# A vision tower on one core: wider projection, mixer groups of four, a new order in attention, and products that nothing reads

## The diff under test

- The projection of a window is two products of 98 columns in one PSUM bank, where it was four of 49 in two banks.
- TensorE's program has the attention products and the norms' first slot ahead of the values; norm units, roots, offsets and copies move between slots, on ScalarE, VectorE and GpSimd too.
- `idle_products` puts matmuls whose output nothing reads on TensorE: four of 256 columns early in each attention and four at its end, seven of 448 at the mixer's end, five of 448 at the router's end.
- The mixer's SiLUs come in groups of four, its two forcing operations are one of twice the width, and GpSimd takes the finished units one step earlier.

```diff
--- before.py
+++ after.py
@@ -75,6 +75,12 @@
     if isinstance(value, int) and value <= 0:
         return
     eng.wait_ge(sem, value)
+
+
+def idle_products(nc, n, out, weights, moving):
+
+    for _ in range(n):
+        nc.tensor.matmul(out, weights, moving, start=True, stop=True)
 
 
 def load_ln_exp(nc):
@@ -415,7 +421,7 @@
         ps_o = pb("ps_o", [P, 512])
         OUT = slice(0, 4 * TOK)
         DENOMINATORS = [16 + r % 16 for r in range(32)]
-        SCORES, PROJ = slice(0, 2 * QH * TOK), slice(2 * QH * TOK, 2 * QH * TOK + TOK)
+        SCORES, PROJ = slice(0, 2 * QH * TOK), slice(2 * QH * TOK, 2 * QH * TOK + PAIR)
         FIRST_HALF, SECOND_HALF = slice(0, HALF), slice(HALF, 2 * HALF)
 
         eps_set = sem("eps_set")
@@ -464,9 +470,7 @@
                     pe.wait_ge(biased, min(s + 4, U))
                     wait(pe, x_ready, s)
                     for i in range(2):
-                        for f in range(2):
-                            x = 2 * i + f
-                            last = nc.tensor.matmul(ps_s[C * i:C * i + C, f, PROJ], wt(b, "pT"), oT[s % 2][:, x * TOK:(x + 1) * TOK], start=True, stop=True)
+                        last = nc.tensor.matmul(ps_s[C * i:C * i + C, 0, PROJ], wt(b, "pT"), oT[s % 2][:, i * PAIR:(i + 1) * PAIR], start=True, stop=True)
                     last.then_inc(p_ps, 1)
 
                 def values(s):
@@ -554,17 +558,20 @@
                 for s in range(FIRST, LAST):
                     if live(s):
                         scores(s)
-                    if live(s - 1):
-                        values(s - 1)
                     if live(s - 2):
                         attend(s - 2)
                     norms(s, 0)
+                    if live(s - 1):
+                        values(s - 1)
                     if live(s - 3):
                         project(s - 3)
                     if live(s - 1):
                         transpose_probs(s - 1)
                     norms(s, 1)
                     norms(s, 2)
+                    if s == 2 - NW // 2:
+                        idle_products(nc, 4, ps_v[:, 0:HID], con("centre"), wt(b, "w1T"))
+                idle_products(nc, 4, ps_v[:, 0:HID], con("centre"), wt(b, "w1T"))
 
             @block.scalar
             def _(act):
@@ -628,10 +635,10 @@
                     behind(s - 1, 1)
                     roots(s - 1, 1)
                     behind(s - 1, 2)
-                    roots(s - 1, 2)
                     if live(s - 1):
                         exponential(s - 1)
                     behind(s, 0)
+                    roots(s - 1, 2)
                     if live(s - 2):
                         inverse_denominators(s - 2)
                     roots(s, 0)
@@ -695,7 +702,7 @@
                     dve.wait_ge(p_ps, s + 1)
                     dve.wait_ge(offset_added, 2 * (r + 1))
                     image = X[:, 0:CLS].rearrange("p (f y x) -> p f y x", f=2, x=SIDE)
-                    own = ps_s[:, :, PROJ].rearrange("p f (y x) -> p f y x", x=WS)
+                    own = ps_s[:, 0, PROJ].rearrange("p (f y x) -> p f y x", f=2, x=WS)
                     for y, y0, ny in window_pieces(b, r):
                         for x, x0, nx in column_pieces(b, c):
                             dst = image[:, :, y:y + ny, x:x + nx]
@@ -706,9 +713,9 @@
                     place_norms(s - 1, 0)
                     if live(s):
                         add_bias(s)
+                    place_norms(s - 1, 1)
                     if live(s - 2):
                         spread_denominators(s - 2)
-                    place_norms(s - 1, 1)
                     place_norms(s - 1, 2)
                     if live(s):
                         maxima(s)
@@ -761,14 +768,14 @@
 
                 for s in range(FIRST, LAST):
                     doubles(s - 2, 0)
-                    doubles(s - 2, 1)
                     if live(s + 1):
                         spread_queries_keys(s + 1)
-                    offsets(s - 3, 1)
-                    offsets(s - 1, 0)
+                    doubles(s - 2, 1)
+                    doubles(s - 2, 2)
+                    offsets(s - 1, 1)
                     if live(s):
                         shift(s)
-                    doubles(s - 2, 2)
+                    offsets(s - 1, 0)
 
 
 class NormPlan:
@@ -778,7 +785,7 @@
 
 
     Unit = namedtuple("Unit", "n which row half made")
-    INSIDE = {(1, 0): ((0, 1), (1, 0), (2, 0)), (1, 1): ((3, 0), (4, 0), (5, 0)), (2, 0): ((5, 1), (6, 0), None), (2, 1): ((7, 0), (7, 1), None)}
+    INSIDE = {(1, 0): ((0, 2), (1, 0), (2, 1)), (1, 1): ((3, 1), (4, 0), (5, 0)), (2, 0): ((5, 1), (6, 0), None), (2, 1): ((7, 0), (7, 2), None)}
     AHEAD = {0: ((4, 0), (5, 0), (6, 0)), 1: ((4, 1), (5, 1), (6, 1))}
     BEHIND = {0: ((3, 2), (4, 1), None), 1: ((4, 0), (5, 0), None)}
 
@@ -1107,12 +1114,12 @@
         UNITS = NCH + 1
         LAST = UNITS - 1
         PER = NCH // 2
-        GROUP = 6
+        GROUP = 4
         eps = sb("eps", [P, 1])
         ones = sb("ones", [P, CH])
         sq, lnv = ([sb(f"{nm}{i}", [P, CH]) for i in range(2)] for nm in ("sq", "lnv"))
         rstd = [sb(f"rstd{i}", [P, CH]) for i in range(2)]
-        drive = [[sb(f"drive{i}_{c}", [P, CH]) for c in range(2)] for i in range(2)]
+        drive = [sb(f"drive{i}", [P, 2, CH]) for i in range(2)]
         turned = [[sb(f"turned{i}_{c}", [P, CH]) for c in range(2)] for i in range(2)]
         state, part = sb("state", [P, 2, 2]), sb("part", [P, 2, 2])
         act = [sb(f"act{i}", [P, CH]) for i in range(GROUP)]
@@ -1192,6 +1199,8 @@
                         product(j)
                 for j in rest:
                     product(j)
+                pe.wait_ge(ln_ready, UNITS)
+                idle_products(nc, 7, ps_n[0][:, 0:CH], tw("DBD"), u_cols[:, 0:CH])
 
             @block.scalar
             def _(sc):
@@ -1282,8 +1291,7 @@
                     at, n = unit(k)
                     dve.wait_ge(b_ps, k + 1)
                     wait(dve, summed, 2 * (k - 2))
-                    for c in range(2):
-                        stt(drive[k % 2][c][:], ps_b[k % 2][:, 0:n], tw("bB"), powers.lead[:, c, :], ALU.add, ALU.mult).then_inc(forced, 1)
+                    stt(drive[k % 2][:], ps_b[k % 2][:, 0:n].unsqueeze(1).to_broadcast([P, 2, n]), tw("bB"), powers.lead[:], ALU.add, ALU.mult).then_inc(forced, 2)
 
                 def running_sum(k, c):
                     f, p = (k - 1) % 2, k % 2
@@ -1292,8 +1300,8 @@
                         dve.wait_ge(state_ready, max(2, 2 * k - 2))
                     else:
                         wait(dve, cz_ready, k - 1)
-                    dve.wait_ge(forced, 2 * k + c + 1)
-                    nc.vector.tensor_tensor_scan(turned[p][c][:], ones[:], drive[p][c][:], state[:, c, f:f + 1], ALU.mult, ALU.add).then_inc(summed, 1)
+                    dve.wait_ge(forced, 2 * k + 2)
+                    nc.vector.tensor_tensor_scan(turned[p][c][:], ones[:], drive[p][:, c, :], state[:, c, f:f + 1], ALU.mult, ALU.add).then_inc(summed, 1)
 
                 def hold(k):
                     at, n = unit(k)
@@ -1353,10 +1361,10 @@
                     for i in (2 * k, 2 * k + 1):
                         if i < UNITS:
                             add_u(i)
-                    if k > 10:
-                        leave(order[2 * (k - 11)])
-                        leave(order[2 * (k - 11) + 1])
-                for j in order[2 * (UNITS - 11):grouped]:
+                    if k > 9:
+                        leave(order[2 * (k - 10)])
+                        leave(order[2 * (k - 10) + 1])
+                for j in order[2 * (UNITS - 10):grouped]:
                     leave(j)
 
 
@@ -1379,6 +1387,7 @@
         prod1, prod2 = sb("prod1", [P, 8, E]), sb("prod2", [P, 2, 2 * E])
         both = sb("both", [P, 2, 2 * 2 * E])
         ps = ctx.enter_context(nc.psum_tensor("route_ps", [P, 512], F32))
+        ps_idle = ctx.enter_context(nc.psum_tensor("route_ps_idle", [P, 512], F32))
         made, by_pe, by_act, by_pool = sem("made"), sem("by_pe"), sem("by_act"), sem("by_pool")
         spread_ready = sem("spread_ready")
         with nc.Block() as block:
@@ -1392,6 +1401,7 @@
                 for g in range(2):
                     last = nc.tensor.matmul(ps[:, g * 64:(g + 1) * 64], tw(f"pick{g}"), both[:].rearrange("p a b -> p (a b)"), start=True, stop=True)
                 last.then_inc(by_pe, 1)
+                idle_products(nc, 5, ps_idle[:, 0:CH], tw("all_ones"), ew1[:, 0:CH])
 
             @block.scalar
             def _(act):
```

## The program it belongs to

```python
def _swin_block(x, p, shift, rpi, amask):          # 8 heads of 8, windows of 7x7 tokens, twice: shift 0 and 3
    shortcut = x
    h = _layernorm(x, p['n1g'], p['n1b']).reshape(B, H, W, C)
    ...
    qkv = (xw @ p['qkv_w'].T + p['qkv_b'])...
    attn = jnp.einsum('bhnd,bhmd->bhnm', q * SCALE, k) + rpb (+ amask)
    attn = jax.nn.softmax(attn, axis=-1)
    o = jnp.einsum('bhnm,bhmd->bhnd', attn, v)...
    o = o @ p['proj_w'].T + p['proj_b']
    x = shortcut + h.reshape(B, H * W, C)
    y = _layernorm(x, p['n2g'], p['n2b'])
    y = jax.nn.gelu(y @ p['w1'].T + p['b1'], approximate=False)
    return x + y @ p['w2'].T + p['b2']

# mixer, over the sequence of 3137 tokens
Bu = u @ W_B.T + b_B
x_new = s * x - dt*s*a * z + dt*s*Bu
z_new = dt*s * x + s * z + dt*dt*s*Bu
x = gelu(z_t @ W_C.T + b_C + u @ W_D.T + b_D)
out = x * sigmoid(x) + u

# experts: one choice of two of eight experts for each image, from the mean of its tokens
logits = mean(x) @ Wr + br;  softmax;  capacity scale;  softmax;  top 2;  softmax
h = gelu(x @ W1[e] + b1[e]);  y = h @ W2[e] + b2[e];  out = layernorm(sum_e w_e * y + x)

h = tokens(x);  h = concat([cls_tok, h])
h = h + mixer(layernorm(h))
h = h + experts(layernorm(h))
```

## The kernel as it stood

| what | value |
|---|---|
| median of three runs | 918.51 us |
| profiled execution, its own time | 921.08 us |
| its span | 919.2 us |
| TensorE matmul busy | 820.9 us (89%) |
| ScalarE busy | 673.9 us (73%) |
| VectorE busy | 627.8 us (68%) |
| GpSimd busy | 505.5 us (55%) |
| mean granted TensorE clock | 0.944 |

### One profiled run, no edit

How to read it: one execution, slowest core, us unless ns; L and a number is a source line. 1 busy time by engine, 2 the same in 40 slices (tenths; PEclk the granted TensorE clock), 3 DMA queues, 4 the chain that set the end, 5 groups by cost and what they waited for, 6 DMA issues and landing times. The chain is left out here.

```text
span 919.2 us, 27928 instructions
## 1 busy us (share of the span) xinstructions
PE 820.9 (89%) x11050; PEld 496.7 (54%) x11050; DVE 627.8 (68%) x1406; ACT 673.9 (73%) x1324; POOL 505.5 (55%) x577
## 2 busy tenths in 40 slices
PE   6789999999999799899999999987998779747996
PEld 2257777777777433577777777764333344323342
DVE  3648888888888312388888888885124997778448
ACT  4567888888887665578888888877665757654677
POOL 5068877887787000588788778872741858100000
PEclk9989999999999799599999999998898989777999
DMA  3000000000000000000000000000100000000003
GB/s 105 1 2 2 3 3 2 4 3 3 3 2 2 1 1 1 2 2 4 3 3 3 4 2 3 4 2 2 56 0 1 0 1 0 0 0 1 1 21 121
DMA packets 4072, 8.67 MB, mean 9 GB/s; under 512 B 834, under 2 KB 3112, under 8 KB 3944
## 3 DMA queue, kind: packets, MB, share of 16 engines
q1 hardware_dynamic: 3944, 6.90, 2.3%
HBM read 3.68 MB, written 3.21 MB: 7 GB/s over the span
## 5 line engine op out<-in xcount | busy, mean ns | idle before, releaser
L755 POOL TENSOR_TENSOR at_prob<-at_prob,at_mx 98x784 f32<-98x784 f32 x128 | 192.2, 1502 | 98.1 <-DVE at_mx L667 96.8
L662 DVE TENSOR_TENSOR at_prob<-at_ps_s,table 98x784 f32<-98x784 f32 x128 | 124.1, 969 | 38.2 <-PE at_ps_s L457 38.1
L457 PE MATMUL at_ps_s<-k_bd,q_bd 64*98 64x196 f32 x1024 | 119.8, 353 | 8.5 <-DVE X L702 4.2
L667 DVE TENSOR_REDUCE at_mx<-at_prob 98x16 f32<-98x784 f32 x128 | 122.5, 957 | 0.1
L577 ACT ACTIVATE at_prob<-at_prob 98x784 f32<-98x784 f32 x128 | 109.0, 852 | 18.1 <-POOL at_prob L755 17.9
L488 PE MATMUL at_ps_t<-common,at_prob 98*98 98x98 f32 x1024 | 114.0, 255 | 6.0 <-ACT at_prob L577 6.0
L582 ACT ACTIVATE at_probT<-at_ps_t 98x784 f32<-98x784 f32 x128 | 104.2, 814 | 7.4 <-PE at_ps_t L488 6.0
L733 POOL TENSOR_TENSOR k_bd<-at_k_sb,common 128x392 f32<-128x392 f32 x128 | 109.0, 852 | 0.0
L488 PEld LDWEIGHTS at_ps_t<-common,at_prob 98*98 98x98 f32 x1024 | 88.1, 128 | 15.7 <-ACT at_prob L577 8.5
L457 PEld LDWEIGHTS at_ps_s<-k_bd,q_bd 64*98 64x98 f32 x1024 | 77.6, 165 | 34.2 <-issue 18.3
L739 POOL TENSOR_SCALAR X<-X,folded_pb 128x392 f32<-128x392 f32 (+2 forms) x34 | 40.9, 1206 | 90.5 <-PE at_ps_t L523 90.5
(11 more groups left out here) (212 smaller groups left out, 1499.4 us busy)
## 6 DMA issues: line engine op xcount, KB each, us to landing
out<-res SPq DMA_DIRECT2D x14, 224.0 KB, 2.0
block_w<-in_blocks SPq DMA_DIRECT2D x2, 485.5 KB, 4.6
pat<-in_patches SPq DMA_DIRECT2D x12, 56.0 KB, 2.9
ew<-in_ew SPq DMA_DIRECT2D x1, 512.0 KB, 4.1
tail_w<-in_tail_w SPq DMA_DIRECT2D x1, 475.5 KB, 3.2
table<-in_biases SPq DMA_DIRECT2D x2, 150.1 KB
ew<-in_ew SPq DMA_DIRECT2D x1, 256.0 KB, 4.3
common<-in_common SPq DMA_DIRECT2D x1, 204.0 KB, 2.8
```

Source lines behind the costliest of these rows:

```text
L457: last = nc.tensor.matmul(ps_s[0:PAIR, h, f * QH * TOK:(f + 1) * QH * TOK], q_bd[s % 2][r, f, :, :].rearrange("p i q -> p (i q)"), k_bd[s ...
L662: nc.vector.tensor_tensor(prob[s % 2][:], ps_s[0:PAIR, :, SCORES].rearrange("p h (f x) -> p h f x", f=2), own, ALU.add).then_inc(biased, 1)
L667: nc.vector.reduce_max(mx[s % 2][:], prob[s % 2][:].rearrange("p h f (j k) -> p (h f j) k", k=TOK), AX.X).then_inc(max_ready, 1)
L755: nc.gpsimd.tensor_tensor(scored, scored, mx[s % 2][:].unsqueeze(2).to_broadcast([PAIR, 2 * NH, TOK]), ALU.subtract).then_inc(shifted, 1)
```

## On the chip

New time over old: 0.9903, so faster.

The changed kernel takes 909.95 us (median of four runs, 907.91 to 911.91) against 918.63 us: a ratio of 0.9903, with a 95% interval from 0.9875 to 0.9931. It is 8.7 us faster, where the prediction said 16. The profiled execution took 911.91 us.

A forecast was written before the change was run, and what follows sets the result against it. The prediction took TensorE to bound both attentions; gains of 10 (attentions) + 4 (clock at attention starts) + 2 (clock at later stages) + 3 (mixer) = 19 us, counted as 16, gave 902.5 us, range 890 to 913.

The forecast's parts named there:

- TensorE sets the pace: Both attentions: TensorE, busy 22.57 of 23.0 us, was taken to bound a window of 3.83 us.
- 10 us of net gain: Both attentions: the projection's 15 us less 5 us given back for waiting on ScalarE's copy.
- a projection's 15: Attention windows: half the projection instructions, 0.37 to about 0.25 us, saving 0.12 us in each of 128 windows, 15 us.
- an order's loss of 5: Attention windows without a norm product between: TensorE waits a little for ScalarE's copy of transposed probabilities, costing 5 us.
- The 6 us of the clock: Products that nothing reads: 3 us at second attention, 1 at first, 2 ahead of channel norm, experts and MLPs.
- the mixer's 3 us: Mixer: 2 us from groups of four and earlier last VectorE operations, 1 us from one forcing operation for two.
- the 3 us that were taken off it: Whole kernel: the gains summed to 19 us, of which only 16 were counted.
- The way to the other side: Attentions: 0.3 us copy wait in all 128 windows costs 38 us, kernel about 932 us; slower by over 0.5%: 0.08.

## Afterwards

### Why the prediction was right in its direction and twice too large

**The main cause: the new order in the attentions, which a wider projection then sharpens.** In the new order TensorE makes the attention products ahead of the values, and the other engines' norm work, copies and offsets move with it; the wider projection is two products of 98 columns instead of four of 49. The kernel before with these two and nothing else of the change took 907.62 us against 918.45 us (ratio 0.9876). With the projection alone it took 918.05 us (0.9988, interval to 1.0006). The changed kernel with only the old order put back took 916.68 us, and with only the old projection 914.88 us, against 909.95 us. So the order with the new projection is worth about 10 us, the projection on the old order nothing that can be measured, and on the new one 5 us.

**"TensorE sets the pace" was the step that failed.** The prediction took every 0.12 us off TensorE's work for 0.12 us off the window, since the engine was busy 22.57 us of 23.0 us. But matmul ends are modelled, and the engine had waits between instructions. In an attention's last seven windows, which have fewer norm products among them, a loop set the pace before: scores, values and attention products on TensorE, then shuffle, maxima and residual addition in VectorE's fixed order, then the next scores, which waited 0.34 us for the addition. It took 3.63 us a window; with the wider projection alone 3.62 us, and the wait grew to 0.40 us. In the full rows of eight windows that projection left a row at 31.44 us (31.42 before, which is 3.93 us a window and not the prediction's 3.83), while the idle time of TensorE's weight loads ahead of scores and transposes grew by 4.4 us in 190 us. The Trainium skill's page "Perfetto Trace Analysis", in "Tensor Engine Instruction (MATMUL, LD_WEIGHTS)", says that the profiler estimates the end of a matmul instead of observing it. The trace agrees: the scores' piece before is given 0.91 us from 286.97 us, and the values' begins at 287.81 us, 0.84 us later.

**The new order was priced as a loss and was the gain.** The forecast took 5 us off for TensorE's wait for ScalarE's copy of the transposed probabilities. That wait came: 8.2 us of idle weight loads in 190 us, where 2.1 us stood before. But with the attention products ahead of the values, the denominators are there when VectorE comes for them, and the values' 0.61 us leave the loop, which then takes 3.39 us instead of 3.63 us a window; the last seven windows went from 26.08 to 24.70 us. Full rows went from 31.42 to 31.19 us. With the order but four products of 49 columns, they take 31.53 to 31.61 us, so there TensorE sets the pace, and the projection's 0.05 us count: eight times 0.05 is 0.4 us a row. (With these four products TensorE is busy 186.9 of 190 us, and the full rows are 0.1 us slower than in the old order: there the order pays only together with the projection.) The waits that had to be read were those of the other engines: VectorE waited 15.6 us in 190 us for the inverse denominators before and 3.4 us after, while its wait for the scores rose from 9.5 to 28.7 us. The order was tried as a whole, with what it moves on all four engines; which move carries how much of the full rows stays open.

**The projection was mis-sized.** It was taken from 0.37 us down to 0.25 us, 15 us in 128 windows. It measures 0.32 us: the columns that stream are the same, and only 0.05 us go with half the instructions. That is 6.4 us in 128 windows, of which 4.9 us were found with the new order and 0.4 us, within the noise, on the old one.

**The products that nothing reads were expected to give 6 us and give nothing.** Without them the changed kernel took 908.13 us (ratio 0.9885 against 0.9903, overlapping intervals). The clock's side came as forecast: over the 23 us behind the second attention's start it is 0.79, and without the products 0.70; at the first MLP TensorE works at 2.4 GHz from the start, where the kernel before was at 1.2 GHz, behind 8 us in which its matmuls were busy 4.1 us. What failed is the price. The second attention's start was to give 3 us and the first's 1 us. Compared with the kernel without the products, the scores of the second attention are 0.7 us shorter (241.2 against 241.9 us) and those of the first 0.6 us longer. The MLPs gain 1.4 and 1.5 us and the channel norm 0.8 us. But the four products of 256 columns delay the norm work at the attentions' heads by 1.8 and 1.3 us, and the MLPs by 1.2 and 1.1 us, and the router takes 0.6 us more (1.8 us in two other kernels that keep the products). The slow start of the second attention, 0.55 before, was in part the luck of one trace: with nothing but the projection changed, the clock there is 0.70, and the scores take 245.8 us instead of 248.0 us.

The experts show why a faster start need not help. Their second products need weights that VectorE picks, and in all eight traces the first of them starts 6.3 us after the stage's first product, at either clock. These are the waits of the changed kernel from 820 to 832 us (total us, times, longest):

```profile
PEld ex_ps_y L1537 <- DVE w_sel L1567: 2.5, 1, 2.5
...
PE ex_ps_y L1537 <- DVE w_sel L1567: 1.7, 1, 1.7
```

Behind that wait the clock fell in this trace, as the stretches show (the last numbers are clock, DMA share and GB/s):

```profile
828.00:830.00 2.00, 1.98 (x8) 0.48 (x8) 0.00 (x0) 0.00 (x0) 0.00 (x0) 0.80 0.00 0
830.00:832.00 2.00, 2.00 (x8) 1.12 (x8) 1.82 (x7) 0.00 (x0) 0.00 (x0) 0.50 0.00 0
```

The stage took 54.2 us there and 52.5 us without the products. That loss can't be put down to the products: with them and the old projection the wait was the same 2.5 us, the clock didn't fall, and the stage took 52.5 us, as it did in the two other kernels that keep them. So the products gave the experts nothing, and the 1.6 us are what this one trace shows.

**The mixer was expected to give 3 us and gives about 1, within the noise.** With it put back the kernel took 910.85 us against 909.95 us (ratios 0.9919 and 0.9903, overlapping intervals), and its stage 91.0 us instead of 89.9 us. Both parts are there: one forcing operation takes 1.14 us where two took 1.28 us, and four additions of GpSimd follow the last SiLUs instead of six (5.19 us against the 7.35 us of the kernel before). But GpSimd now takes finished units one step earlier, beside VectorE's scans. A scan takes 1.12 us when GpSimd is idle. When a GpSimd operation is running as it begins, it ends 0.95 us after that operation does: it takes 1.44 us with 0.49 us of the operation left, and 1.95 us with 1.00 us left. The 28 scans take 42.0 us, where they took 37.1 us with the mixer put back and 39.4 us in the kernel before. The Trainium skill's page "SBUF — State Buffer", in "Who interferes with whom", says that a VectorE instruction with two SBUF inputs contends with a GpSimd instruction that reads SBUF. The trace agrees: the scan reads two such inputs and takes up to 1.95 us beside such an addition, against 1.12 us alone.

**Why the total still fell in the range.** 909.95 us lies within 890 to 913 us, and that is luck in its largest term. The attentions were given 10 us of net gain, through a projection's 15 and an order's loss of 5, and got about that the other way round. The 6 us of the clock and 2 of the mixer's 3 us are the miss; the sum was 19 us, and the 3 us that were taken off it had no term of their own. The way to the other side, a wait of 0.3 us for the copy in every window, did not come: the loads waited 21 times in 48 windows, 8.2 us in all, and more than that was given back elsewhere. (The gains set against it add up to 24 us and not 25, which moves its 932 us by 1 us.)

### What to carry to other kernels

An engine that the profile shows 98% busy may still be waiting for a loop that goes through another engine's fixed order. Before pricing a saved instruction, follow one step around, from a wait of the engine to its releaser and on until the step closes, and see whether the saving lies on that loop. When two changes act on the same step, time each alone and both together: here one was worth nothing alone and 5 us behind the other. Work that only keeps a clock up is bought from the stage that it stands in: here it gave 3.7 us in the MLPs and the channel norm and cost 6 us in the attentions' heads and tails and the router. It would have to stand in idle time, ahead of a stage that can use the speed; no run here has that.

### What the runs showed of the hardware

- A scan of 448 columns on VectorE over two SBUF inputs takes 1.12 us alone. With a GpSimd addition running as it begins, it ends 0.95 us after the addition, 1.95 us in all with 1.00 us of the addition left. The other way round, an addition begun beside a running scan takes 1.94 us instead of 1.14 us: one waits for the other to end.
- Four fp32 products of 49 columns and two of 98 over the same weights take 0.37 and 0.32 us from start to the start of the work behind them: at this size the columns count, and instructions little.
- One VectorE operation over 896 columns takes 1.14 us, where two over 448 take 1.28 us.
- The mixer's stage with the very same program took 90.8 us in the kernel before and 89.3 us behind the faster attentions; the stretch at 1.2 GHz at its start lasted 6.8 us in the one and 3.4 us in the other. A stage's time is not known to better than 1 to 2 us here from one trace.
